# Expert items and score products: the downward product moved into the quarter of the next item's inner products

**Profiler page.** The page is one execution under the profiler, slowest core; times in us unless marked ns, Lnnn a source line. Parts: engine busy times, 40 slices in busy tenths (PEclk is TensorE's granted clock), DMA queues, the critical chain, the costliest instruction groups (busy, mean ns, idle before and its releaser), DMA issues.

```text
span 1690.1 us, 24047 instructions
## 1 busy us (share of the span) xinstructions
PE 1255.7 (74%) x7110; PEld 677.6 (40%) x7198; DVE 1250.9 (74%) x4139; ACT 923.2 (55%) x2172; POOL 304.7 (18%) x400
## 2 busy tenths in 40 slices
PE   6878978887622332346798988888899898987986
PEld 2444444444211111123145655523465345665621
DVE  5988988989689999976865655588666874554573
ACT  3888888897344444420454555555444454543555
POOL 0110202002000000003674001066210160100051
PEclk7989999889855555555799999989999999989999
DMA  3010100100095000012323566543211134545421
GB/s 116 24 66 11 47 30 20 61 1 1 16 330 180 1 11 9 3 32 85 114 79 97 166 173 174 153 106 65 61 27 23 59 93 131 148 115 142 127 81 27
DMA packets 171850, 135.40 MB, mean 80 GB/s; under 512 B 75218, under 2 KB 149271, under 8 KB 171667
## 3 DMA queue, kind: packets, MB, share of 16 engines
q1 hardware_dynamic: 163561, 119.83, 24.5%
q0 software_dynamic: 6528, 13.64, 3.0%
q10 hardware_dynamic: 1632, 0.39, 0.1%
HBM read 95.96 MB, written 47.27 MB: 85 GB/s over the span
## 4 chain that ended last, share of the span: by engine, by line
PE 38%; DVE 35%; issue 7%; DMA 7%; ACT 7%; SPq 4%; POOL 1%; POOLq 0%; ACTq 0%; DVEq 0%
PE PS L573 34%; DVE RA L1727 6%; DVE nmx L1482 4%; DVE RA L1731 4%; PE PS L569 4%; DVE RA L1285 4%; DVE RA L1288 3%; DMA yd<-RA 2%; DMA RA<-yd,RA 1%; DMA yd<-RB 1%; DVE RB L1285 1%; DVE RB L1288 1%; POOL RA L2109 1%; SPq L2221 1%; ACT RA L1873 1%
## 5 line engine op out<-in xcount | busy, mean ns | idle before, releaser
L573 PE MATMUL PS<-RA 128*128 128x128 f32 (+6 forms) x2281 | 528.7, 344 | 81.2 <-DVE nmx L1482 39.2
L1482 DVE TENSOR_REDUCE nmx<-PS 128x1 f32<-128x512 f32 x512 | 345.9, 684 | 242.2 <-PE PS L573 241.1
L1923 ACT ACTIVATE RA<-PS 128x512 f32<-128x512 f32 x512 | 300.9, 599 | 189.0 <-PE PS L573 183.2
L573 PEld LDWEIGHTS PS<-RA 125*128 125x128 bf16 (+4 forms) x2368 | 236.7, 132 | 319.2 <-DVE nmx L1482 123.2
L573 PE MATMUL PS<-RA,Vs 128*32 128x512 f32 x1240 | 199.1, 636 | 2.2 <-ACT RA L1923 0.7
L2049 ACT ACTIVATE RA<-RA 128x8 f32<-128x8 f32 x511 | 107.5, 210 | 142.7 <-DVE RA L1727 142.5
L569 PE MATMUL PS<-ident,RB 128*128 128x128 f32 (+2 forms) x331 | 62.5, 333 | 158.9 <-DVE RB L1660 142.7
L1902 ACT ACTIVATE RA<-PS 128x256 f32<-128x256 f32 (+1 forms) x144 | 55.0, 382 | 165.5 <-PE PS L573 164.2
L2109 POOL DMA_INDIRECT RA<-yd,RA x96 | 94.5, 984 | 266.0 <-DMA yd<-RA 153.7
L1285 DVE TENSOR_SCALAR RA<-PS 128x1024 f32<-128x1024 f32 x96 | 116.9, 1217 | 22.1 <-PE PS L573 21.6
L1873 ACT ACTIVATE RA<-RA,nm 128x512 f32<-128x512 f32 x192 | 128.7, 724 | 3.2 <-POOL nm L2183 3.1
(11 more groups left out here) (305 smaller groups left out, 1865.3 us busy)
## 6 DMA issues: line engine op xcount, KB each, us to landing
RA<-scr SPq DMA_DIRECT2D x288, 96.0 KB
RA<-wd SPq DMA_DIRECT2D x48, 384.0 KB, 4.1
RA<-wd SPq DMA_DIRECT2D x96, 160.0 KB, 2.7
xd<-Otok SPq DMA_DIRECT2D x36, 256.0 KB, 3.3
RA<-xd SPq DMA_DIRECT2D x64, 128.0 KB, 3.1
scr<-parts SPq DMA_DIRECT2D x48, 128.0 KB
yd<-RB SPq DMA_DIRECT2D x48, 128.0 KB, 2.7
wd<-in_L_ffn_W SPq DMA_DIRECT2D x2, 2048.0 KB, 15.5
```

What stands on the lines that cost most here:

```text
L573: return e.matmul(o, l, r, start=first, stop=last)
L1482: e.tensor_reduce(nmx[:, (g + lx) % 3, c:c + 1], bank[(6, 0)[i % 2]], AX.X, ALU.max, negate=True).then_inc(*ROWMAX.up(layer, n, i))
L1923: e.activation(chunk(layer, k, i), bank[(1, 5)[i % 2]], ACT.Exp).then_inc(*EXP.up(layer, k, i))
```

**Old kernel.**

| | before |
|---|---|
| time, median of 3 runs | 1696.98 us |
| time of the profiled execution | 1691.93 us |
| its span | 1690.1 us |
| TensorE matmul busy | 1255.7 us (74%) |
| VectorE busy | 1250.9 us (74%) |
| ScalarE busy | 923.2 us (55%) |
| GpSimd busy | 304.7 us (18%) |
| layer 0's attention, most of it: 120 to 480 us | TensorE 286.14, VectorE 311.03, ScalarE 275.83 us busy of 360.00 |
| layers 2 and 3, most of them: 860 to 1640 us | TensorE 676.03 us busy of 780.00 |

**Computes.**

```python
def _L2_ffn_ref(hidden_states, router_w, w_gate, w_up, w_down, sh_gate, sh_up, sh_down, sh_gate_w):
    ...
    topk_w, topk_idx = jax.lax.top_k(probs, TOP_K)          # 4 of 32 experts; layer 3: 2 of 16
    topk_w = topk_w / jnp.sum(topk_w, axis=-1, keepdims=True)
    ...
    act = jax.nn.silu(g) * u
    eo = jnp.einsum('tei,eih->teh', act, w_down)
    routed = jnp.einsum('te,teh->th', combine, eo)
    sh = jax.nn.silu(x @ sh_gate) * (x @ sh_up) @ sh_down
    ...
x = L0_attn_x
xn = _layernorm(x, axis=-1)
x = x + _L0_attn_ref(xn, ...) + _L0_ffn_ref(xn, ...)
...
xn = _layernorm(x, axis=-1)
x = x + _L2_attn_ref(xn, ...) + _L2_ffn_ref(xn, ...)
xn = _layernorm(x, axis=-1)
x = x + _L3_attn_ref(xn, ...) + _L3_ffn_ref(xn, ...)
return x
```

**Modification.** In the plan, "down" of item i moves from the quarter of "gated" i + 1 to the quarter before it, behind "turned" i + 2 and "hidden" i + 1, which change places. A quarter's expert tasks stand between the two score products on TensorE, and ahead of the exponential on ScalarE, by a new `late_step`. Results have six buffers in place of three, in another place of on-chip memory. In layer 0, GpSimd's four split operations are cut into ten pieces, two in a step, each behind a negation.

```diff
-    YOs = (RB[:, 11520:12288].rearrange("p (u k) -> p u k", u=3), RA[:, 10496:10880].rearrange("p (u k) -> p u k", u=3))
+    YOs = (RB[:, 0:1536].rearrange("p (u k) -> p u k", u=6), RB[:, 5504:6272].rearrange("p (u k) -> p u k", u=6))
...
             if i >= first:
-                steps.append(fetch + ([("hidden", i + 1)] if i + 1 < end else []) + ([("turned", i + 2)] if nsh <= i + 2 < end else []))
-            steps.append(([("gated", i + 1)] if i + 1 < end else []) + ([("down", i)] if i >= first else []) + coming)
+                steps.append(fetch + ([("turned", i + 2)] if nsh <= i + 2 < end else []) + ([("hidden", i + 1)] if i + 1 < end else []) + [("down", i)])
+            steps.append(([("gated", i + 1)] if i + 1 < end else []) + coming)
...
-    def both(step, expert_step, beside_step, early_step):
+    def both(step, expert_step, beside_step, early_step, late_step=lambda layer, n, i: None):
...
                     for task in plan[layer].get((m, i), ()):
                         expert_step(layer - 2, task)
+                for layer, m in now:
+                    late_step(layer, m, i)
                 for layer, m in now:
                     beside_step(layer, m, i)
...
# TensorE
         def step(layer, n, i):
-            lx, k, at_ = layer - 2, n - LAG, 4 * n + i - ROUTE_LATE[layer]
             if n < 64:
...
                 free[bk] = [(ROWMAX, layer, n, i)]
+
+        def late_step(layer, n, i):
+            lx, k, at_ = layer - 2, n - LAG, 4 * n + i - ROUTE_LATE[layer]
             if 0 <= k < 64:
...
# ScalarE
-                if i - nsh >= 3:
-                    act.wait_ge(YOUT[i % 3], lx, i - 3)
-                e.copy(YOs[lx][:, i % 3, :], bank[3 + i % 2][:, 0:128 * G]).then_inc(*YO_A.up(lx, i))
-
-        def step(layer, n, i):
+                if i - nsh >= 6:
+                    act.wait_ge(YOUT[i % 6], lx, i - 6)
+                e.copy(YOs[lx][:, i % 6, :], bank[3 + i % 2][:, 0:128 * G]).then_inc(*YO_A.up(lx, i))
+
+        def late_step(layer, n, i):
...
-        both(step, expert_step, beside_step, early3)
+        both(lambda layer, n, i: None, expert_step, beside_step, early3, late_step)
...
# GpSimd
+        def piece_of(b, q):
+
+            i, piece = [(i, c) for i in range(4) for c in cuts(1024, 3 if i % 2 else 2)][q]
...
-            if n % 16 in (6, 7, 8, 9) and n < 48:
-                part_of(0, n // 16 + 1, n % 16 - 6)
+                if n % 16 in (6, 7, 8, 9, 10) and n < 48:
+                    piece_of(n // 16 + 1, 2 * (n % 16 - 6) + u)
```

More of the change, by code:

```diff
@@ L254, in build @@
     XGFIRST = [loads(f"xgfirst{i}") for i in range(4)]
-    YOUT = [loads(f"yout{i}") for i in range(3)]
+    YOUT = [loads(f"yout{i}") for i in range(6)]
     GATH = [loads(f"gather{i}") for i in range(6)]
@@ L1092, in pe_program @@
         to_features(2, (1, 2, 3))
-        both(step, expert_step, beside_step, early3)
+        both(step, expert_step, beside_step, early3, late_step)
     def dve_program(dve):
@@ L2093, in part_of @@
                 e.tensor_tensor(parts[:, 2, :, :], QK[:, :, :], parts[:, 1, :, :], ALU.subtract).then_inc(*PARTS_P.up(layer, b))
+        def piece_of(b, q):
+            i, piece = [(i, c) for i in range(4) for c in cuts(1024, 3 if i % 2 else 2)][q]
+            c = slice(*piece)
+            qk = QK[:, :, :].rearrange("p w k -> p (w k)")[:, c]
+            p = [parts[:, j, :, :].rearrange("p w k -> p (w k)")[:, c] for j in range(3)]
+            if q == 0:
+                pool.wait_ge(MISC_A, "k", 0, b)
+                pool.wait_ge(SPLIT_OUT[(b - 1) % 2], 0, b - 1)
+            if i:
+                pool.wait_last(PARTS_P)
+            if i == 0:
+                ins = e.tensor_copy(p[0], qk)
+            elif i == 1:
+                ins = e.tensor_tensor(qk, qk, p[0], ALU.subtract)
+            elif i == 2:
+                ins = e.tensor_copy(p[1], qk)
+            else:
+                ins = e.tensor_tensor(p[2], qk, p[1], ALU.subtract)
+            ins.then_inc(*PARTS_P.up(*((0, b) if q == 9 else ())))
         def expert_step(lx, task):
@@ L2100, in expert_step @@
                 if i == 0:
-                    for u in range(3):
+                    for u in range(6):
                         pool.wait_ge(YOUT[u], lx, "all")
@@ L2360, in expert_step @@
                 e.dma_start(yd[lx][128 * r:128 * r + 128 * G, :].rearrange("(t p) d -> p t d", p=128),
-                            YOs[lx][:, i % 3, :].rearrange("p (t d) -> p t d", d=128)).then_inc(*YOUT[i % 3].up(lx, i))
-                YOUT[i % 3].mark(lx, "all")
+                            YOs[lx][:, i % 6, :].rearrange("p (t d) -> p t d", d=128)).then_inc(*YOUT[i % 6].up(lx, i))
+                YOUT[i % 6].mark(lx, "all")
         xin = T["L0_attn_x"].rearrange("b s d -> (b s) d").rearrange("(n p) d -> p n d", p=128)
```

**Estimate beforehand.** TensorE sets the pace in layers 2 and 3 (busy 676.03 of 780.00 us). Of 45.2 us of its waits for copies and shared additions, 28 are kept: 1697 - 28 = 1669 us, range 1645 to 1690.

**Outcome.** Faster: a run takes 1.5% less time than it did.

The changed kernel takes 1672.14 us (median of 8 runs, 1662.53 to 1676.61) where the kernel before takes 1696.58 us (8 runs): 24.4 us less, a ratio of 0.9852 with a 95% interval of 0.9827 to 0.9878. The forecast was 1669 us. One later execution of the kernel before, beside the last two experiments, took 6238.28 us in a slow state and is left out of what follows.

The account below looks back on a forecast made before the run.

Parts of the forecast that it names:

- The copy and the shared addition hold TensorE up: Layers 2 and 3: TensorE waits 28.0 us for result copies, 17.2 for shared additions; most of 45.2 leaves the critical path.
- 28 of the 45 us are kept: Layers 2 and 3: of 45.2 us of TensorE waits removed, 28 us come off the kernel's end.
- the 17 us that it left off: Layers 2 and 3: the part of the 45 us of waits not expected to come off the end; 28 kept.
- bunched work: TensorE, layers 2 and 3: one quarter has turning, 1.11 us of inner products and a downward product, the next none; unpriced.
- waits for row maxima: TensorE at line 1482, layers 2 and 3: 21.4 us of waits that stay and may grow.
- For the splits in pieces I count nothing: Layer 0: no gain counted for cutting the splits into pieces, nor for the layer-0 stage.
- Six buffers: Result copies that waited for a store of three items ago get six buffers, serving the same wait; no separate size.
- The way to the other side: Moved downward product waits for VectorE's gating: 0.5 us at 144 items loses 72 us, giving 1724 us; slower 0.08.

Follow-up runs that it names:

- the last two experiments: The new task order alone on the kernel before: 1674.68 us; and the changed kernel with score products together on TensorE alone: 1655.99 us.

**Why the forecast held, and where its terms were off.**

**Main cause.** The kernel became 24.4 us faster (1696.58 to 1672.14 us), mainly because the downward product was moved. With this move alone, on the kernel before, it took 1674.68 us in place of 1692.33, 17.7 us less; with the move alone taken back from the changed kernel it took 1691.08 us, 18.9 us more than the changed kernel and only 2.1 us less than the kernel before beside it. The total is a sum of unlike parts, though: the cut splits of layer 0 and the six buffers add to the move's gain, and parting the score products takes about as much as these two give. In both kernels the turning and the inner products changed places along with the move, and no run parts the two. Shared items have nothing to turn, so the 17.2 us of waits for their additions can't have left through that; for the copies it puts at most the 0.38 us of two transposes ahead of each of 28 waits, by estimate 11 of their 28.0 us at most.

**The copy and the shared addition hold TensorE up: right.** The forecast said that 28.0 us of TensorE's waits for result copies and 17.2 us for shared additions come from the old order and mostly leave. After, the copies are not among TensorE's waits, and the additions stand at 1.0 us. With the old order put back, the additions' waits were 34.9 us. With the move alone the two were 13.1 and 0.4 us.

**28 of the 45 us are kept: a little too much for the move and the buffers, wrong as an account of the whole.** The forecast worked out no sum for the 17 us that it left off; it named bunched work and waits for row maxima. The move alone gave 17.7 us, and six buffers in place of three 4.2 to 7.6 more. What took the rest is not the row maxima: they stayed (19.4 us before, 19.4 with the move alone, 20.2 after). Of the 45.2 us, 13.1 stayed as waits for copies with the move alone, and others came out from under the old waits: for gathered rows that had not landed, 7.6 us before and 18.2 with the move alone (19.0 after), and for gating, 1.5 us before and 7.0 with the move alone.

**Parted score products: a term that was missing.** The forecast saw TensorE's bunched quarters but gave no price to placing the expert tasks between the two score products (the second of which takes the products with the values along). With these put together again on both engines the kernel took 1653.22 us, and on TensorE alone 1655.99: 16 to 19 us less than the changed kernel, by the gains over the kernels before beside them 12 to 15.5. Together, the waits for gating and division were 7.8 to 8.9 us in three kernels, apart (with the move) 20.2 to 20.4 in three. These 12 us are most or all of the cost; if there is a rest, it was not located. By the code, with the products apart the next maximum's product comes behind the weights' product, so VectorE's reduction, and the gating and division behind it, start later, while the next turning and downward product come no later. This reading fits the waits; TensorE's order as the cause is shown, the chain through VectorE is argued.

**"For the splits in pieces I count nothing": wrong.** With whole splits put back the changed kernel took 1684.59 us, 12.5 more (15.8 by the gains over the kernels before beside them). In the kernel before, six VectorE operations of 0.69 us took 1.05 to 1.85 while a GpSimd split operation of 2.13 us ran, 5.5 us together, and after there is none. The rest of the 12.5 us was not accounted for. The forecast looked at who waited for whom; an operation that is itself longer shows in no list of waits. The longest duration of that line, 1849 ns against a median of 690, was there to be read.

**Six buffers: right in kind, small.** With three, the kernel took 1676.31 us, 4.2 more (7.6 by the gains over the kernels before beside them). ScalarE then waited 38.6 us for stores, of which 12.6 reached TensorE. The move alone, which has three buffers, still had 13.1 us of copy waits on TensorE.

**The way to the other side: real and small.** The forecast's worst case was 0.5 us of exposed gating at each of 144 items, 72 us. TensorE's waits for gating rose from 1.5 to 11.3 us, and to 7.0 with the move alone: 0.04 to 0.07 us an item.

So the time lay 3 us from the forecast partly by luck: a missing gain in layer 0 (5.5 us shown, up to 12.5 or 15.8) and a missing loss in layers 2 and 3 (12 to 19 us) were of like size.

**What to carry to other kernels.**

When a buffer is filled, read and freed by three engines in turn, place the task that ends its use a whole round ahead of the next writer (two quarters here), not one slot: that move alone gave 17.7 us here. Try the parts of a change one by one even when the whole is faster; this one had a part in it that cost 12 to 19 us, and the kernel without it took 1653.22 us. In a profile look at the longest duration of a line as well as its median and its waits: an operation that is held up while it runs appears in no list of waits.

**What the runs showed of the hardware.**

VectorE's operation with two inputs in on-chip memory does not share with GpSimd but stands: begun 0.84 us into a GpSimd operation of 2.13 us it took 1.84 us in place of 0.69, and 1.24 and 1.05 us where it began 1.43 and 1.63 us into one. In each of these it ended 0.55 us after GpSimd's operation. VectorE's 1.22 us operations that read PSUM were not held up beside the same GpSimd operation, and GpSimd work cut to 0.85 us or less and begun beside them cost VectorE nothing here (none of its 256 operations with two inputs took over 0.696 us).
